# Moving the group-convolution evacuations ahead of the step's own work, in a fused graph-convolution and gated-recurrent kernel

**Profiler page.** How to read it: one execution, slowest core, us unless ns; L and a number is a source line. 1 busy time by engine, 2 the same in 40 slices (tenths; PEclk the granted TensorE clock), 3 DMA queues, 4 the chain that set the end, 5 groups by cost and what they waited for, 6 DMA issues and landing times.

```text
span 614.2 us, 8294 instructions
## 1 busy us (share of the span) xinstructions
PE 536.9 (87%) x2907; PEld 446.0 (73%) x2907; DVE 440.7 (72%) x976; ACT 372.2 (61%) x691; POOL 211.4 (34%) x258
## 2 busy tenths in 40 slices
PE   3929988879999988897998998887999999999981
PEld 2827767758888777776787876776778888888860
DVE  4575755558989954657996975546888897878775
ACT  2438544446777554473786655536588677677754
POOL 7161212112653221311664323121345323424325
PEclk9959998979999988988998998999999999999995
DMA  5756500000000000000000000000000000000002
GB/s 150 176 156 164 130 20 1 1 1 0 2 1 1 1 28 18 0 19 1 17 1 19 0 1 2 17 2 18 1 18 0 19 1 13 6 18 18 1 18 68
DMA packets 35566, 17.27 MB, mean 28 GB/s; under 512 B 4273, under 2 KB 35502, under 8 KB 35526
## 3 DMA queue, kind: packets, MB, share of 16 engines
q1 hardware_dynamic: 33152, 15.78, 9.9%
q10 hardware_dynamic: 1926, 0.79, 0.5%
q0 software_dynamic: 448, 0.19, 0.2%
HBM read 12.54 MB, written 4.19 MB: 27 GB/s over the span
## 4 chain that ended last, share of the span: by engine, by line
PE 50%; DVE 27%; ACT 12%; POOL 6%; issue 3%; ACTq 1%; DVEq 0%; POOLq 0%
PE p L949 10%; PE p L951 10%; PE p L950 10%; PE p L936 6%; PE p L943 5%; DVE cg L770 4%; DVE cg L773 4%; DVE hT L737 4%; DVE dg L735 3%; PE p L883 3%; ACT rg L535 3%; DVE hlo L724 3%; POOL rs L360 2%; POOL dg L387 2%; DVE xn L671 2%
## 5 line engine op out<-in xcount | busy, mean ns | idle before, releaser
L387 POOL TENSOR_TENSOR dg<-hT,ng 128x512 f32<-128x512 f32 x80 | 122.1, 1527 | 368.1 <-ACT ng L545 368.1
L770 DVE SCALAR_TENSOR_TENSOR cg<-p,biasc,rg 128x512 f32<-128x512 f32 x80 | 59.9, 749 | 119.3 <-ACT rg L535 119.0
L949 PE MATMUL p<-hhi,wh 128*128 128x512 f32 x240 | 102.8, 428 | 4.0 <-ACT zg L543 3.6
L949 PE MATMUL p<-ghi,wf 128*128 128x512 f32 x240 | 106.3, 443 | 0.0
L950 PE MATMUL p<-glo,wf 128*128 128x512 f32 x240 | 98.1, 409 | 0.0
L951 PE MATMUL p<-ghi,wf 128*128 128x512 f32 x240 | 97.7, 407 | 0.0
L533 ACT COPY nat<-p 128x512 f32<-128x512 f32 x64 | 37.6, 588 | 97.2 <-PE p L936 96.6
L950 PE MATMUL p<-hlo,wh 128*128 128x512 f32 x240 | 94.9, 395 | 0.0
L951 PE MATMUL p<-hhi,wh 128*128 128x512 f32 x240 | 94.9, 395 | 0.0
L535 ACT ACTIVATE rg<-p,gb 128x512 f32<-128x512 f32 x80 | 55.1, 689 | 39.6 <-PE p L951 33.6
L724 DVE TENSOR_TENSOR hlo<-hT,hhi 128x512 fp32r<-128x512 f32 x80 | 70.0, 875 | 5.6 <-ACT hhi L513 4.6
(11 more groups left out here) (122 smaller groups left out, 828.6 us busy)
## 6 DMA issues: line engine op xcount, KB each, us to landing
xn<-in_x_dram SPq DMA_DIRECT2D x8, 512.0 KB, 5.2
an<-in_adj_dram SPq DMA_DIRECT2D x8, 512.0 KB, 7.1
out_dram<-xn SPq DMA_DIRECT2D x16, 256.0 KB, 2.3
w<-in_L_gnn_W_dram SPq DMA_DIRECT2D x2, 640.0 KB, 5.5
xt<-in_x_dram SPq DMA_DIRECT2D x16, 50.0 KB
zg<-in_L_gnn_weight_dram ACTq DMA_DIRECT2D x1, 320.0 KB, 4.3
xt<-in_x_dram SPq DMA_DIRECT2D x8, 36.0 KB
xt<-in_x_dram SPq DMA_DIRECT2D x12, 24.0 KB
```

Of the source, the lines that this page charges most:

```text
L387: nc.gpsimd.tensor_tensor(dg[:, w.k % 2, :], hT[:, w.slot, :], ng[:, w.k % 2, :], ALU.subtract).then_inc(d_ok, 1)
L770: STT(cg[:, p, :], PH[:], bhn, rg[:, p, :], ALU.add, ALU.mult).then_inc(t1_ok, 1)
L949: MM(bank[:], w[:, 0, cols], xhi, start=start, stop=False)
```

**Old kernel.**

| | before |
|---|---|
| median of three runs | 617.41 us |
| the profiled execution's own time | 616.46 us |
| its span in the profile | 614.2 us |
| TensorE (PE) busy | 536.9 us (87%) |
| VectorE (DVE) busy | 440.7 us (72%) |
| ScalarE (ACT) busy | 372.2 us (61%) |
| GpSimd (POOL) busy | 211.4 us (34%) |
| chain that ended last | PE 50%, DVE 27%, ACT 12%, POOL 6%, issue 3% |

**Task.**

```python
def L0(x, adj, W1, b1, W2, b2, fusion_w):       # GROUPS: 25, 9, 7, 6 and 6 of the nodes 0 to 24
    norm_w = softmax(fusion_w)
    for g, idx in enumerate(GROUPS):
        A = adj[:, idx][:, :, idx] + eye;  dinv = sum(A, -1) ** -0.5     # 0 where the sum is 0
        A = dinv[:, :, None] * A * dinv[:, None, :]
        h = relu(A @ (x[:, idx] @ W1[g]) + b1[g])
        fused[:, idx] += norm_w[g] * relu(A @ (h @ W2[g]) + b2[g])
    return fused

def L1(x, adj, mask, weight, w_ih, w_hh, b_ih, b_hh):
    A, h = (adj != 0), x
    for l in range(5):
        agg = einsum('bij,bid->bjd', A, h @ weight[l])
        gi, gh = agg @ w_ih.T + b_ih, h @ w_hh.T + b_hh
        r, z = sigmoid(gi_r + gh_r), sigmoid(gi_z + gh_z)
        n = tanh(gi_n + r * gh_n)
        h = (1 - z) * n + z * h
    return h * mask[..., None]

x = layernorm(x + L0(x, adj, ...));  out = layernorm(x + L1(x, adj, nodemask, ...))
```

**Patch.** On ScalarE and VectorE the evacuations of a convolution piece stand at the head of the window's list, before the copy of the turned state, the sigmoid and the blend. The pieces are dealt anew: the first tiles of the second product move up beside the other half, and the output is cut in two windows. GpSimd takes the sums over groups (`gather`) and the 0/1 adjacency (`ones`, by slots instead of whole chunks) in the windows. Row statistics are taken for a whole slot at once, and the row updates on ScalarE sit in other windows. In the prologue four of the five weight products move behind the convolution, the first four graphs are added and normalised on their own (half on VectorE), slots 2 and 3 are normalised on GpSimd, and slot 1 enters inside window 0.

```diff
...
 class Plan:
-    ONES = 0
-    ADJ, Y, HA, HB, SA, SB, OUT, GATHER, BACK = 2, 3, 4, 5, 6, 7, 8, 9, 10
-    DEGREES, SCALED, SPREAD = 12, 14, 15
-    STATS1 = {11 + 2 * j + h: (j, h) for j in range(SLOTS) for h in range(2)}
-    APPLY1 = {(13 + 2 * j + h) % PER: (j, h) for j in range(SLOTS) for h in range(2)}
-    STATS2 = {2 + 4 * j + h: (j, h) for j in range(SLOTS) for h in range(2)}
-    APPLY2 = {4 + 4 * j + h: (j, h) for j in range(SLOTS) for h in range(2)}
+    ADJ, Y, HA, HB, SA, SB, OA, OB, GATHER, BACK, REST = 2, 3, 4, 5, 6, 7, 8, 9, 10, 11, (12, 13)
+    DEGREES, SCALED, SPREAD = 10, 12, 13
+    ONES = {5: 0, 6: 1, 7: 2, 8: 3}
+    STATS1 = {14: 0, 15: 1, 16: 2, 17: 3}
+    APPLY1 = {15: [(0, 0)], 16: [(0, 1), (1, 0)], 17: [(1, 1), (2, 0)], 18: [(2, 1)], 19: [(3, 0)], 0: [(3, 1)]}
+    STATS2 = {4: 0, 6: 1, 8: 2, 9: 3}
+    APPLY2 = {7: [(0, 0), (0, 1)], 10: [(1, 0), (1, 1)], 11: [(2, 0)], 12: [(2, 1)], 13: [(3, 0)], 14: [(3, 1)]}
...
+            def ones(visit):
+                pool.wait_ge(xa_in, 64 * (visit // SLOTS) + 64)
+                ab = an[:, visit * SB:(visit + 1) * SB, :]
+                nc.gpsimd.tensor_scalar(ab, ab, 0.0, 0.0, ALU.is_equal, ALU.is_equal).then_inc(a_ok, 1)
+            def gather(c):
+                n_add = 0
+                pool.wait_ge(oa_ok, c + 1)
+                for t in TB:
+                    g, k, b0 = TILES[t]
+                    pool.wait_ge(ob_ok, (NG - 1) * c + g)
+                    for i, v, n in runs(GROUPS[g]):
+                        if n_add:
+                            pool.wait_ge(gathered, ADDS * c + n_add)
+                        n_add += 1
+                        into, these = gather_part(t, i, v, n)
+                        nc.gpsimd.tensor_tensor(into, into, these, ALU.add).then_inc(gathered, 1)
+            def norm1(visit):
+                o = visit % SLOTS
+                pool.wait_ge(ln1_rs, visit + 1)
+                for q in EVERY:
+                    xq = xn[:, visit * SB + q, :]
+                    last = nc.gpsimd.tensor_scalar(xq, xq, rs1[:, o, q:q + 1], nm1[:, o, q:q + 1], ALU.mult, ALU.add)
+                last.then_inc(ln1_pool, 1)
...
             spread(1)
             for visit in range(SLOTS):
+                ones(visit)
+            deviation1(0)
+            deviation1(1)
+            for visit in (2, 3):
                 deviation1(visit)
+                norm1(visit)
             for w in ALL_WINDOWS:
+                c = next_chunk(w)
+                if c is not None and w.i == Plan.GATHER:
+                    gather(c)
                 pool.wait_ge(n_ok, w.k + 1)
                 nc.gpsimd.tensor_tensor(dg[:, w.k % 2, :], hT[:, w.slot, :], ng[:, w.k % 2, :], ALU.subtract).then_inc(d_ok, 1)
-                done1, done2 = stats1(w), stats2(w)
-                if done1 and SB - 1 in done1[1]:
-                    deviation1(done1[0])
-                if done2 and SB - 1 in done2[1]:
-                    deviation2(done2[0])
+                if stats1(w) is not None:
+                    deviation1(stats1(w))
+                if stats2(w) is not None:
+                    deviation2(stats2(w))
+                if c is not None and w.i in Plan.ONES:
...
             norm1(1)
-            begin(0, PL)
-            aggregated(0)
-            norm1(2)
-            begin(1, PM)
...
             for w in ALL_WINDOWS:
                 k, s, p = w.k, w.slot, w.k % 2
-                if w.out == "step":
-                    act.wait_ge(T_ps, w.turned + 1)
-                    nc.scalar.copy(nat[:, w.old], PT[:].rearrange("p (b d) -> p b d", b=SB)).then_inc(nat_ok, 1)
-                act.wait_ge(r_ps, k + 1)
-                nc.scalar.activation(rg[:, p, :], PR[:], ACT.Sigmoid, bias=gb[:, 0:1]).then_inc(r_ok, 1)
-                if apply1(w):
-                    norm1(*apply1(w))
-                if apply2(w):
-                    norm2(*apply2(w))
-                if w.enter is not None:
-                    begin(w.enter, PL)
-                act.wait_ge(z_ps, k + 1)
-                nc.scalar.activation(zg[:, p, :], PZ[:], ACT.Sigmoid, bias=gb[:, 1:2]).then_inc(z_ok, 1)
-                act.wait_ge(c_ok, k + 1)
-                nc.scalar.activation(ng[:, p, :], cg[:, p, :], ACT.Tanh, bias=bin_).then_inc(n_ok, 1)
-                if w.feed:
-                    aggregated(k + 2)
-                if w.turn == "step":
-                    act.wait_ge(h_ok, k)
-                    nc.scalar.copy(hhi[:, w.prev, :], hT[:, w.prev, :]).then_inc(hi_ok, 1)
...
                         hidden_b1(c)
                     if w.i == Plan.SA:
                         second_a(c)
-                    if w.i == Plan.OUT:
-                        output(c)
+                    if w.i == Plan.OA:
+                        output_a(c)
+                    if w.i == Plan.OB:
+                        output_b(c)
+                if w.out == "step":
+                    act.wait_ge(T_ps, w.turned + 1)
+                    nc.scalar.copy(nat[:, w.old], PT[:].rearrange("p (b d) -> p b d", b=SB)).then_inc(nat_ok, 1)
+                act.wait_ge(r_ps, k + 1)
+                nc.scalar.activation(rg[:, p, :], PR[:], ACT.Sigmoid, bias=gb[:, 0:1]).then_inc(r_ok, 1)
+                for visit, some in apply1(w):
+                    norm1(visit, some)
+                for visit, some in apply2(w):
+                    norm2(visit, some)
+                if w.enter is not None and k >= 2:
+                    state(w.enter, PL)
+                    high_state(w.enter, PL)
+                if k == 0:
+                    state(1, PM)
+                act.wait_ge(z_ps, k + 1)
+                nc.scalar.activation(zg[:, p, :], PZ[:], ACT.Sigmoid, bias=gb[:, 1:2]).then_inc(z_ok, 1)
+                act.wait_ge(c_ok, k + 1)
+                nc.scalar.activation(ng[:, p, :], cg[:, p, :], ACT.Tanh, bias=bin_).then_inc(n_ok, 1)
+                if k == 0:
+                    aggregated(1, PT)
+                if k < 2:
+                    high_state(w.enter, PL)
+                if w.feed:
+                    aggregated(k + 2, PG)
+                if k < 2:
+                    state(w.enter, PL)
+                if w.turn == "step":
...
+            def add(c, first, some=range(PACK)):
                 dve.wait_ge(xa_in, 64 * c + 64)
                 dve.wait_ge(f_ps, c + 1)
+                lo, hi = (0, 1) if first else (1, CB // PACK)
                 xc = xn[0:FN, c * CB:(c + 1) * CB, :].rearrange("p (t k) d -> p t k d", k=PACK)
-                for q in range(PACK):
-                    TT(xc[:, :, q, :], xc[:, :, q, :], banks(c)["f"][q * NP:q * NP + FN, :].rearrange("p (t d) -> p t d", d=D),
-                       ALU.add).then_inc(x_ok, 1)
-            def ones(c):
...
-                dve.wait_ge(xa_in, 64 * c + 64)
-                ab = an[:, c * CB:(c + 1) * CB, :]
-                TS(ab, ab, 0.0, None, ALU.not_equal).then_inc(a_ok, 1)
...
                 last.then_inc(ln1_st, 1)
+            def low_weights(l):
+                dve.wait_ge(prep_hi, l + 2)
+                TT(wf[:, l, 1, :], P[WF_BANKS[l]][:, 0:GATES], wf[:, l, 0, :], ALU.subtract).then_inc(prep_lo, 1)
+            def half_norm1(visit, some):
+                o = visit % SLOTS
+                dve.wait_ge(ln1_rs, visit + 1)
+                for q in some:
+                    xq = xn[:, visit * SB + q, :]
+                    last = TS(xq, xq, rs1[:, o, q:q + 1], nm1[:, o, q:q + 1], ALU.mult, ALU.add)
+                last.then_inc(ln1_dve, 1)
...
             hidden_b0(0)
-            second_b(0)
+            low_weights(0)
+            second_b1(0)
+            second_b2(0)
+            low_weights(1)
             degrees(1)
-            ones(0)
             gather(0)
             scaled(1)
-            add(0)
-            for visit in range(SLOTS):
-                norm1(visit)
-            def lo_state(m):
+            low_weights(2)
+            add(0, True)
+            norm1(0)
+            add(0, False)
+            half_norm1(0, HALVES[1])
+            norm1(1)
+            low_weights(3)
+            low_weights(4)
...
-            for m in range(2):
-                lo_state(m)
-                lo_neighbours(m)
+            lo_state(0, PL)
+            lo_neighbours(0, PG)
+            norm1(2)
+            norm1(3)
+            lo_state(1, PM)
             for w in ALL_WINDOWS:
                 k, s, p = w.k, w.slot, w.k % 2
+                c = next_chunk(w)
+                if c is not None:
+                    if w.i == Plan.ADJ:
+                        adjacency(c)
+                    if w.i == Plan.Y:
+                        neighbours(c)
+                    if w.i == Plan.HB:
+                        hidden_b0(c)
+                    if w.i == Plan.SA:
+                        second_b1(c)
+                    if w.i == Plan.SB:
+                        second_b2(c)
+                    if w.i == Plan.BACK:
+                        add(c, True)
```

(225 more changed lines are left out.)

115 lines of the change are left out of this document (57 added, 58 removed).

**Estimate beforehand.** TensorE's waits for evacuations at the end of ScalarE's and VectorE's lists, and the clock they cost, were taken to bound the windows; 27 + 8 + 8 - 3 + 4 = 44 us off 617.4 gives 573 us, between 557 and 592.

**After the run.** The kernel now needs 7.2% less time.

The changed kernel takes 570.7 us in the median of four runs (569.55 to 572.05), against 616.14 us (four runs, 610.16 to 617.59) for the kernel before. The ratio is 0.928 with a 95% interval of 0.9211 to 0.935.

A forecast was written before the change was run, and what follows sets the result against it.

The forecast's parts named there:

- What bounds the windows: In windows with a convolution piece, TensorE waits for banks ScalarE and VectorE empty last, ahead of recurrent products.
- four large waits: TensorE's four waits for evacuations, 29.6 us over three chunks; some 27 us expected back.
- small ones: Small TensorE waits of the same kind (first products after the adjacency, turned state): about 8 us back.
- The clock: In the window stretches where TensorE idles, 0.10 of granted clock is lost, elsewhere less; 8 us should return.
- The prologue: Before the windows: smaller adds, four weight products and slot 1's entry off the path, GpSimd's 0/1 pass added; 4 us gained.
- GpSimd's new work in the windows: Sums and adjacency leave VectorE, not the limit there; sums ahead of GpSimd's own subtraction are charged 3 us.
- The other side: GpSimd's new work and evacuations before the sigmoid delay gates: some 50 windows at 1 us, 623 us; chance of slower 0.04.

**Why the prediction was right, and where two of its terms were not.**

The forecast was 573 us (557 to 592) and 44 us of gain; the kernel took 570.7 us, and the span of the profiled execution is 46.9 us shorter. The main cause of the gain is the place of the evacuations in the lists of ScalarE and VectorE. With that one part put in the kernel before, and nothing else changed, it took 567.5 us against 615.2 us. The stretch from the first to the last reset gate (the sigmoid of `rg`, one to each of the 80 windows) fell by it from 542.9 to 492.9 us; the whole change brings it to 492.3 us.

- **What bounds the windows.** The forecast said that TensorE waits for banks which the other engines empty only at the end of their lists, ahead of recurrent products that it could run. This held. TensorE's idle time between the first and last reset gates fell from 39.6 to 7.1 us, 32.5 us less. The forecast had 27 us for four large waits and 8 us for small ones, less 3 us for GpSimd, 32 us. The reason is order, not speed: ahead of the reset gate ScalarE and VectorE had idle time (VectorE sat idle 119.0 us waiting for the gate, and 54.1 us after the change), and at the head of the list the evacuations use it. They still wait there for the piece's product, 24.8 us in all on ScalarE and 8.7 us on VectorE after the change, but that product stands ahead of the gate's in TensorE's list. The page "PSUM — Partial Sum Buffer" of the Trainium skill says under "Engine vs sequencer instructions" that the queues of ScalarE, VectorE and GpSimd are strictly first in, first out, and that matmuls start and complete in program order. The traces agree: moving the same instructions within two lists, and nothing else, removed every wait of TensorE for a convolution bank, with the work of both engines unchanged to 1%.
- **The clock.** The forecast took back 8 us from the granted clock. This term was too small by half. Over ten equal parts of the stretch between the gates the clock before was 0.97, 0.94, 1.00, 0.91, 0.97, 0.94, 0.94 and then 1.00 three times, which is 0.33 x 54.29 = 17.9 us lost; after, one part has 0.97, 1.5 us. So 16.4 us came back, and TensorE's busy time fell by 18.1 us for the same products. The clock followed the idle time: in the kernel before, behind 6.0 us in which TensorE worked 2.06 us, the granted clock was 0.51 for the next 5.0 us of solid work, close to the lower of its two levels, 1.2 GHz. Once the gaps are gone nearly all those stretches go with them, not half.
- **The prologue.** The forecast counted 4 us of gain from shorter adds, weight products moved out of the way and the later entry of slot 1. This step failed: the first reset gate came 3.7 us later (56.8 against 53.1 us). It had named GpSimd's 0/1 pass ahead of the first deviation and priced it too low. Four passes of 1.9 us, 7.59 us, stand on the chain, and the statistics wait for them from 39.3 to 46.4 us. In runs on one chip the first gate started at 59.1 and 59.2 us with that pass on GpSimd, at 53.2 us with it on VectorE (four passes in 1.43 us), and at 53.3 us with the old prologue; the kernel with it on VectorE took 563.2 us, 8 us less than one with the pass on GpSimd (571.3 us; there the sums and 0/1 passes of the windows were on VectorE). So the pass makes up the whole loss, and the rest of the new prologue gained nothing. (On that chip TensorE took 2.3 to 2.6 us longer over two of the convolution products of chunk 0 in every profile with the new prologue, which is why 59.1 and 59.2 us stand there and 56.8 us in the profile of the whole change; what makes those products slower stays open.) Its adds did get shorter, all four of the first slot and not three of four, 1.2 us against 2.8 us. But the loads of the weights are now requested behind adjacency rows, TensorE starts its first transposes at 12.2 us instead of 6.2, and VectorE's first add to x starts at 36.7 us against 36.1 us. That last reading is from the traces alone; the order of the loads was not tried.
- **GpSimd's new work in the windows.** The forecast charged 3 us for sums that stand ahead of GpSimd's own subtraction, and gave the move off VectorE no gain. The size of the charge was near, its path was not: TensorE waits 4.3 us in all, but for the sums themselves, and no wait of TensorE or VectorE for that subtraction shows in the trace after. The move off VectorE did bring nothing: with the sums and the 0/1 passes of the windows back on VectorE the kernel took 571.3 us and the windows 493.1 us, the same within a microsecond.
- **The other side.** Its way to slower was that evacuations ahead of the sigmoid delay every gate. They delay TensorE little, if at all: it idles 7.1 us over 80 windows. By the order of its list, it still has two products and an aggregation to run behind the reset gate's product before it needs that bank again.
- **What cancelled.** The clock returned 8 us more than was counted and the prologue 8 us less, so the total came close by luck, with two terms wrong. The rest of the change, the new dealing, the statistics and the offload, is worth 24.8 us in the windows when the evacuations stand last (the changed kernel took 595.0 us with them put back there) and nothing on top of the move. With its dearer prologue it leaves the whole change no faster than the move alone, 570.7 against 567.5 us.

**What to carry to other kernels.**

Where one engine runs ahead through a fixed list and waits for a bank, look at where the emptying stands in the other engines' lists before making it faster or moving it elsewhere; an idle stretch that both emptying engines already have, here ahead of the reset gate, is the place for it. Cost such a move by the idle time that it removes and by the clock that the idle time took with it, from the granted clock in the same stretches. Before work is moved to GpSimd, look at what else its list carries next: in the windows its passes cost nothing, and in the prologue the same passes cost 5.9 us. And try the parts of a change one by one: here one of them alone did as well as all of them.

**What the runs showed of the hardware.**

- The 0/1 pass over 128x512 f32 takes 1.91 to 2.38 us on GpSimd (two comparisons in one instruction) and 0.41 to 0.43 us on VectorE (one comparison), about five times as long. On a smaller tile the gap is small: the row update 128x128 f32 (multiply and add, the same instruction on both) takes 0.45 us on GpSimd and 0.34 us on VectorE. The page "GPSIMD Engine Reference" of the Trainium skill, under "Elementwise — side-by-side cycle accounting", gives 1.96 times for an add of two f32 tensors. The 0/1 pass is another operation, and its measured ratio is well above that; for it the measurement decides.
- The group sums differ less: a median of 0.39 us on GpSimd and 0.22 us on VectorE for the same eight adds, a ratio of 1.8.
- Two changes that each remove idle time from one stretch did not add up: 50.0 us and 24.8 us alone, 50.6 us together. TensorE's own 485 us of work between the gates is the floor that both run into.
